# Adjacency loads issued by ACT instead of SP, in a four-layer graph kernel

## The edit

The loads of tiles 4 to 21 leave SP's loop and become a stage of ACT's pipeline. In step u ACT writes the codes of tile u, waits for the slot and issues the load of tile u + 5, and makes the row sum of tile u + 3. Tiles 0 to 3 are still loaded by SP.

```diff
             for t in range(2, NT):
                 turn_masks(t)
-                if t == 2:
-                    load_adj(4)
-                if t + 3 < NT:
-                    load_adj(t + 3)
                 if t == 8:
                     sp.wait_ge(S("w_out0"), 32)
                     sp.wait_ge(S("w_out1"), 48)
...
-            pipeline(act, [(0, code_out), (3, row_sum)], until=NT)
+
+            def load_adj(t, s):
+                if t < 4:
+                    return
+                slot = adj_in[t % 3]
+                act.wait_ge(S("b_mask"), t - 2)
+                act.wait_ge(S("b_rowsum"), t - 2)
+                act.wait_ge(S("b_s"), t - 2)
+                if t == NT - 1:
+                    act.dma_start(slot[0:TAIL, 0:N], adj[t * P:N, :]).then_inc(S(f"adj{t % 3}"), 16)
+                else:
+                    act.dma_start(slot[:, 0:N], adj[t * P:(t + 1) * P, :]).then_inc(S(f"adj{t % 3}"), 16)
+            pipeline(act, [(0, code_out), (5, load_adj), (3, row_sum)], until=NT)
```

## The program it belongs to

```python
adj_f = adj_matrix.astype(node_feats.dtype)
s = adj_f @ node_feats[:, 0]                         # layer 0
has_neigh = jnp.sum(adj_matrix, axis=1) > 0
...
mask = (adj > 0).astype(x.dtype)                     # layer 1
agg = mask @ x / jnp.maximum(deg, 1.0)
...
keep = Ab & (jnp.cumsum(Ab.astype(jnp.int32), axis=1) <= neibor_num)   # layer 2
nb_sum = keep.astype(X.dtype) @ X
```

## The kernel as it stood

| what | value |
|---|---|
| time, median of 3 runs | 1510.3 us (1505.73 to 1514.86) |
| profiled execution | 1507.2 us |
| its span | 1505.1 us |
| busy: PE, VectorE (DVE), ACT | 92%, 74%, 49% of the span |
| ACT codes (L902), 66 pieces | 58.4 us |
| ACT row sums (L889), 22 | 54.6 us |
| loads of adjacency tiles (`rows<-in_adj`) | 7.5 us from issue to landing, median |
| turns of masks (L648) | 6.4 us from issue to landing, median (3.5 to 12.1) |

### Its profile

How to read it: one execution, slowest core, us unless ns; L and a number is a source line. 1 busy time by engine, 2 the same in 40 slices (tenths; PEclk the granted TensorE clock), 3 DMA queues, 4 the chain that set the end, 5 groups by cost and what they waited for, 6 DMA issues and landing times.

```text
span 1505.1 us, 31975 instructions
## 1 busy us (share of the span) xinstructions
PE 1389.1 (92%) x13478; PEld 925.8 (62%) x13478; DVE 1119.6 (74%) x1926; ACT 735.9 (49%) x666; POOL 13.5 (1%) x24
## 2 busy tenths in 40 slices
PE   3998767699999999999999999989999999999996
PEld 2544656544444444444344444437999999999996
DVE  4728767899633333589667777669999999999996
ACT  3744768722200000122101111187999999999970
POOL 0010000000000000000000000001000000000000
PEclk9999789999999999999999999989999999999998
DMA  2287999555430001122222223364140340340310
GB/s 91 88 253 232 301 312 276 140 139 153 106 112 28 28 28 28 36 51 54 56 62 76 79 84 112 97 220 145 57 98 21 79 98 17 82 97 3 59 40 20
DMA packets 207181, 152.68 MB, mean 101 GB/s; under 512 B 174684, under 2 KB 174882, under 8 KB 201932
## 3 DMA queue, kind: packets, MB, share of 16 engines
q1 hardware_dynamic: 206784, 148.99, 35.9%
q10 hardware_dynamic: 288, 2.10, 0.3%
HBM read 91.77 MB, written 34.05 MB: 84 GB/s over the span
## 4 chain that ended last, share of the span: by engine, by line
PE 82%; DVE 7%; DMA 6%; issue 2%; ACT 2%; POOL 0%; SPq 0%; DVEq 0%; ACTq 0%; POOLq 0%
PE PS L541 28%; PE PS L1375 27%; PE PS L473 19%; DMA arena<-arena 5%; PE PS L570 3%; DVE rows L1130 2%; PE PS L1324 1%; PE PS L1293 1%; ACT neigh_code L902 1%; DVE arena L1212 1%; PE PS L434 1%; PE PS L1339 1%; PE PS L1343 1%; ACT small L889 0%; DMA arena<-h_rows 0%
## 5 line engine op out<-in xcount | busy, mean ns | idle before, releaser
L1375 PE MATMUL PS<-arena,rows 128*128 128x130 f16 x7744 | 446.6, 221 | 14.1 <-DVE rows L1130 14.1
L1375 PEld LDWEIGHTS PS<-arena,rows 128*128 128x128 fp8e5 x7744 | 445.3, 98 | 15.5 <-DVE rows L1130 15.3
L933 ACT ACTIVATE rows<-arena,small 128x2708 int8<-128x2708 f32 x176 | 432.2, 2537 | 13.1 <-DMA arena<-f_rows 6.8
L541 PE MATMUL PS<-rows,arena 128*128 128x512 f16 x1936 | 422.8, 380 | 5.4 <-DVE rows L361 3.4
L541 PEld LDWEIGHTS PS<-rows,arena 128*128 128x128 bf16 x1936 | 188.3, 98 | 231.5 <-DVE rows L361 3.9
L473 PE MATMUL PS<-arena 128*128 128x512 f16 x1320 | 292.6, 383 | 9.9 <-DMA arena<-arena 9.9
L473 PEld LDWEIGHTS PS<-arena 128*128 128x128 f16 x1320 | 129.3, 99 | 163.6 <-issue 15.3
L388 ACT ACTIVATE small<-small 128x1 f32<-128x1 f32 x88 | 17.5, 199 | 366.1 <-DVE small L310 366.1
L486 DVE TENSOR_SCALAR arena<-neigh_code 128x2816 bf16 (+1 forms) x44 | 71.2, 1618 | 129.6 <-PE PS L541 129.6
L1130 DVE SCALAR_TENSOR_TENSOR rows<-rows,small,neigh_code 128x677 int32<-128x677 int32 x176 | 154.5, 920 | 4.0 <-PE PS L1375 3.0
L1133 DVE SCALAR_TENSOR_TENSOR rows<-rows,neigh_code 128x677 int32<-128x677 int32 x176 | 139.8, 861 | 1.2 <-PE PS L1375 1.1
(11 more groups left out here) (164 smaller groups left out, 1105.0 us busy)
## 6 DMA issues: line engine op xcount, KB each, us to landing
rows<-in_adj SPq DMA_DIRECT2D x21, 1354.0 KB, 7.5
arena<-f_rows SPq DMA_DIRECT2D x8, 1408.0 KB, 10.4
self_rows<-arena SPq DMA_DIRECT2D x22, 256.0 KB, 3.1
arena<-self_rows SPq DMA_DIRECT2D x22, 256.0 KB, 2.6
x_rows<-rows SPq DMA_DIRECT2D x22, 256.0 KB, 2.0
h_rows<-arena SPq DMA_DIRECT2D x22, 256.0 KB, 2.0
arena<-h_rows SPq DMA_DIRECT2D x22, 256.0 KB, 2.7
arena<-x_rows SPq DMA_DIRECT2D x8, 704.0 KB, 7.9
```

Of the source, the lines that this page charges most:

```text
L541: ins = pe.matmul(PS[:, 6 + s, :], blk[:, s, j, :], Y[:, j, part, :], start=j == 0 and part == 0, stop=j == NT - 1 and part == 1)
L933: act.activation(signs[:, s % SRING, 0:N], frow[h % 2][:, 0:N], ACT.Sign, bias=nf2[:, h, j:j + 1], scale=-1.0).then_inc(S("l_sign"), 1)
L1375: ins = pe.matmul(PS[:, b, c:c + 2 * OC], near8[:, unit(h, part, j) % RING, i * P:(i + 1) * P], piece[:, j].rearrange("p s c -> p (s c)"), ...
```

## Expected

The prediction took mask turns in the adjacency stage as the path's recurring link, with transfers near the pace. About a third of 14.7 us, less costs, gave 4 us faster, from 1510.3 to 1506.0 us; range 1493 to 1522 us.

## Measured

The edit cost 2.2% of the run time.

The changed kernel took 1543.45 us (median of 4 runs, 1535.31 to 1548.93) against 1508.68 us for the kernel before (4 runs, 1505.73 to 1514.86): a ratio of 1.0221, 95% interval 1.016 to 1.0282. That is 34.8 us slower. The profiled execution has a span of 1544.8 us, 39.7 us above the 1505.1 us of before.

What follows compares the result with a forecast made beforehand.

Steps and rivals of the forecast that it cites:

- The transfers come close to setting the pace: Adjacency stage, about 158 to 293 us: transfers take a share of 1.10 from 255 to 270 us, leaving little to fill.
- the turn is the recurring link in the path: Adjacency stage's chain of waits: a byte mask's turn takes 4.97 us when it goes well, 8.83, 12.06 and 8.68 in others.
- comes down towards 4.97 us: Three slow turns, issued as soon as their masks are there, would save 3.9 + 7.1 + 3.7 us on the path.
- about a third of 14.7 us is gained: Adjacency stage: of 14.7 us for three turns about a third was counted on; balance put at 4 us faster.
- A turn will still compete with a load, now from another queue: Adjacency stage's transfers: same bytes, share of 1.10; one reason to count on only about a third of 14.7 us.
- A load starts some microseconds later than the row sum alone would allow: Adjacency loads: each also waits for the codes of the tile five before it; no separate size given.
- The way to the other side: Adjacency stage: late loads stall ACT and VectorE 0.7 us in each of 18 tiles, making 1523 us; slower 0.25.
- ACT's cost of issuing the loads: Adjacency stage: ACT, with about 2 us free in 15, must issue the loads itself; no separate size given.

## Afterwards

### Why the prediction was wrong

The main cause of the 34.8 us: the turns of the byte masks (the DMA transposes that SP issues, one for each tile of the adjacency) became slower, not faster, because loads from a second queue were under way beside them. PE's wait for turned masks grew from 30.7 to 64.6 us. With only the loads of tiles 4 and 5 given to ACT the kernel already took 19.6 us more than before, one turn taking 29.1 us; with the same two loads held apart from the turns by two waits it took 2.0 us more. The load's new place, behind the codes of an earlier tile, may be a second cause: with all loads in SP's queue, but each behind the codes, the kernel took 18.4 us more. But there the turns stood behind the codes as well, so the place has no price of its own from that.

- The transfers come close to setting the pace, and the turn is the recurring link in the path: right for the turn. In the eight kernels that were profiled, the wait of PE for turns rises with the span (the two shortest share 30.7 us). The pace of the transfers was read from the busy share of the DMA engines, and that share does not tell what they move: 1.07 went with 163 GB/s in the changed kernel, 1.11 with 349 GB/s before.
- With the loads out of SP's order a turn goes out as soon as its mask is there, comes down towards 4.97 us, and about a third of 14.7 us is gained: this is the step that failed, and it failed in its direction. SP's waiting for row sums did fall, from 27.8 to 9.3 us, but it had hardly been what held the turns: in the kernel before SP still had to wait for PE's counts ahead of 16 of its 22 turns (36.4 us), and this wait grew to 65.5 us. The median turn went from 6.4 to 8.7 us and the longest from 12.1 to 30.4 us. I read the shared queue as an obstacle for the turns. It was also what kept a turn and a load from being mixed: from 170 to 182 us one queue in order moved 349 GB/s; with two queues the engines were as busy and moved 163.
- A turn will still compete with a load, now from another queue: named, and priced at no more than a share of the expected gain. I took competition to be sharing of a fixed rate. From 170 to 182 us the rate itself halved, while PE, VectorE and ACT all stood still: a packet of a turn held a DMA engine for 0.14 us on average, where it took 0.021 us for a turn alone.
- A load starts some microseconds later than the row sum alone would allow: it was not lateness that cost. VectorE's wait for loads was 4.9 us before and 4.8 after. What the place did was to tie load and turn to one event, so that both went out at the same moment (210.3 and 210.3 us, 214.5 and 214.5 us).
- The way to the other side, loads too late for row sum and mask, 0.7 us in each of 18 tiles, 1523 us: right in sign, with the wrong mechanism and under half of the size (12.6 us by its own sum against 34.8), and already above the end of the stated range, 1522 us. It was the turns that were late.
- ACT's cost of issuing the loads was no matter: an issue took 0.34 us, and ACT waited 64.3 us for running counts in the changed kernel against 25.3 before.

How the 34.8 us divide between queue and place stays open. The losses of 19.6 us (two loads in ACT's queue) and 18.4 us (all loads in SP's queue, behind the codes) add up to something near it, but the sum is no explanation: in the changed kernel with the loads of tiles 4 and 5 held apart from the turns, the turn that had taken 30.4 us landed after 7.4, and the kernel still took 35.6 us more than before, because turns of 19.42, 16.25 and 15.77 us appeared later. And the place as it was changed seems to protect: with ACT's queue and the load right after the row sum the loss was 67.8 us in the two shorter of four runs.

The trace tells where the rate went from 170 to 182 us: the turns' queue had 57.6% of the engines' time and moved 0.19 MB, the loads' queue had 49.8% and moved 1.77 MB. The Trainium skill, in "DMA: Bandwidth & Descriptors", section "Queues, rings and completion order", says that each DMA engine takes turns between the queues that have work for it, a packet at a time. That agrees with the turn of tile 2 and the loads of tiles 4 and 5, from two queues, landing within 3.3 us of each other (160.5 + 24.9 = 185.4 us, 163.6 + 25.1 = 188.7 us, 158.3 + 30.4 = 188.7 us), where in one queue they had landed one after another over 6.7 us (166.8 to 173.5 us). Why a packet of a turn takes so much longer beside loads of the other queue, and why some turns are spared, stays open.

### What to carry to other kernels

Before a transfer is moved to another engine's queue, look at what else is then under way on the same DMA engines: a queue in order is also a schedule, and for a DMA transpose among large loads it was worth 20 us in a single place. Judge the DMA engines by bytes moved beside their busy share, since a share of 1.07 hid a halved rate. And when a request is moved, ask which event releases it now, and whether something that it competes with hangs on the same one.

### What the runs showed of the hardware

- A DMA transpose in SP's queue with large loads in ACT's queue took up to 33.1 us, where in the kernel before, with all of them in one queue, it took at most 12.1. A packet of a turn then held a DMA engine for 0.14 us on average, and 0.021 us with the engines to itself. The busy share of the DMA engines showed nothing of it (1.07 against 1.11 from 170 to 182 us).
- The same loads through ACT's queue, with no transpose under way, landed after 6.1 us each, as quick as SP's. The Trainium skill, "DMA: Bandwidth & Descriptors", section "Issuing engines are not separate DMA queues", says that transfers of all issuing engines run on the same 16 DMA engines and interleave, and that a second issuer saves only its issue time. The trace agrees that nothing was gained, and here the interleaving cost more than that saved: 163 against 349 GB/s.
- While PE stood still for a turn, its granted clock was 0.50 (170 to 182 us, the lower of its two levels, 1.2 GHz). The first 22 counting matmuls after that stop took 2.53 us (at 188.76 us, granted clock 0.50), where 22 took 1.23 us at 210.19 us (granted clock 1.00). So such a stop costs about 1.3 us more in the first counts behind it. Before the change there were such waits too: at 224.92 us the counts took 1.23 us (granted clock 1.00), and behind a turn of 8.68 us, at 237.92 us, they took 2.53 us (granted clock 0.50).
